# The first unit reordered: left projections lead, layer 0's linear weights turned by VectorE

**Profiler page.** One profiled execution on the slowest core, in us unless ns is written; L12 is line 12 of the kernel. 1 busy time (PEld: TensorE's weight loads), 2 busy tenths in 40 slices (PEclk: granted clock), 3 DMA queues, 4 the chain that ended last, 5 costly groups with the idle time before them and its releaser, 6 DMA issues.

```text
span 825.5 us, 13444 instructions
## 1 busy us (share of the span) xinstructions
PE 811.7 (98%) x4481; PEld 739.7 (90%) x4481; DVE 685.9 (83%) x1376; ACT 496.3 (60%) x899; POOL 408.0 (49%) x403
## 2 busy tenths in 40 slices
PE   9999999999999999999999999999999999999994
PEld 8998899998899998999988999988999989999883
DVE  6786688879888788897879888798887888978886
ACT  5665554757557475564756647575574755637567
POOL 2443464445646445474455645456464454744534
PEclk9999999999999999999999999999999999999997
DMA  8540403303242150422403233142421505123012
GB/s 231 144 104 9 81 14 77 103 21 83 78 90 90 28 129 24 91 90 49 130 11 80 90 76 104 23 83 76 91 90 29 128 23 128 40 48 119 1 39 76
DMA packets 127667, 62.35 MB, mean 76 GB/s; under 512 B 100592, under 2 KB 127344, under 8 KB 127600
## 3 DMA queue, kind: packets, MB, share of 16 engines
q1 hardware_dynamic: 127456, 61.31, 29.1%
q10 hardware_dynamic: 144, 0.20, 0.1%
HBM read 37.88 MB, written 12.58 MB: 61 GB/s over the span
## 4 chain that ended last, share of the span: by engine, by line
PE 98%; DMA 1%; ACT 0%; issue 0%; POOL 0%; POOLq 0%; SPq 0%; DVE 0%
PE ps_n L447 16%; PE ps_n L446 16%; PE ps_n L445 16%; PE ps_v L445 9%; PE ps_v L447 9%; PE ps_v L446 9%; PE ps_u L447 7%; PE ps_u L445 7%; PE ps_u L446 7%; PE ps_c L445 1%; PE ps_c L447 1%; PE ps_c L446 1%; DMA c_sb<-in_L_gnn_W_lin_dram 1%; PE ps_v L487 0%; ACT h_full L746 0%
## 5 line engine op out<-in xcount | busy, mean ns | idle before, releaser
L1473 POOL TENSOR_TENSOR v_lo<-vb,v_hi 128x384 fp32r<-128x384 f32 x127 | 132.3, 1042 | 154.4 <-ACT v_hi L716 154.4
L730 ACT ACTIVATE n_hi<-ps_n 128x512 fp32r<-128x512 f32 x192 | 114.3, 596 | 119.8 <-PE ps_n L447 119.7
L1050 DVE TENSOR_TENSOR n_lo<-ps_n,n_hi 128x512 fp32r<-128x512 f32 x192 | 131.0, 684 | 53.6 <-ACT n_hi L730 52.7
L445 PE MATMUL ps_v<-wlinT_hi,hT_hi 128*128 128x384 f32 x378 | 127.0, 336 | 0.0
L447 PE MATMUL ps_v<-wlinT_hi,hT_lo 128*128 128x384 f32 x378 | 126.8, 335 | 0.0
L446 PE MATMUL ps_v<-wlinT_lo,hT_hi 128*128 128x384 f32 x378 | 126.6, 335 | 0.0
L1486 POOL TENSOR_TENSOR std<-mv,half 128x4 f32<-128x4 f32 x31 | 38.2, 1231 | 163.2 <-DVE mv L1077 163.2
L447 PE MATMUL ps_n<-hT_hi,wL_lo 128*128 128x512 f32 x288 | 112.9, 392 | 0.0
L716 ACT ACTIVATE v_hi<-vb 128x384 fp32r<-128x384 f32 x128 | 66.6, 520 | 77.0 <-DVE vb L1037 76.7
L446 PE MATMUL ps_n<-hT_lo,wL_hi 128*128 128x512 f32 x288 | 112.6, 391 | 0.0
L447 PE MATMUL ps_n<-hT_hi,wR_lo 128*128 128x512 f32 x288 | 112.4, 390 | 0.0
(11 more groups left out here) (171 smaller groups left out, 1889.9 us busy)
## 6 DMA issues: line engine op xcount, KB each, us to landing
x_in<-in_x_dram SPq DMA_DIRECT2D x60, 192.0 KB, 4.0
out_dram<-y_out SPq DMA_DIRECT2D x15, 768.0 KB, 5.6
x_res<-in_x_dram SPq DMA_DIRECT2D x14, 768.0 KB, 5.1
h_full<-c_sb SPq DMA_DIRECT2D x224, 48.0 KB, 2.0
adjT<-in_adj_dram SPq DMA_DIRECT2D x64, 64.0 KB, 3.6
adj_in<-in_adj_dram SPq DMA_DIRECT2D x16, 256.0 KB, 2.9
x_in<-in_x_dram SPq DMA_DIRECT2D x2, 768.0 KB, 4.9
c_sb<-in_L_gnn_W_left_dram SPq DMA_DIRECT2D x2, 576.0 KB, 6.4
```

What stands on the lines that cost most here:

```text
L445: nc.tensor.matmul(dst, s_hi, m_hi, start=first, stop=False)
L730: nc.scalar.activation(n_hi[:, ch, :, side, :], ps_n[o % 3][:, :].rearrange("p (q i) -> p q i", q=G), ACT.Copy).then_inc(act_nhi, 1)
L1050: nc.vector.tensor_tensor(n_lo[:, ch, :, side, :], ps_n[o % 3][:, :].rearrange("p (q i) -> p q i", q=G), n_hi[:, ch, :, side, :].bitcast(F32),
L1473: nc.gpsimd.tensor_tensor(v_lo[n % 2][:, q, 0:H], vb[:, q % 2, :], v_hi[n % 2][:, q, 0:H].bitcast(F32), ALU.subtract)\
```

**Timings so far.**

- median of 3 runs: 827.73 us (827.35 to 829.67)
- the profiled execution: 827.34 us, its span 825.5 us
- TensorE busy: 811.7 us, 98% of the span
- VectorE, ScalarE, GpSimd busy: 83%, 60%, 49%
- chain of waits that ended last: TensorE 98%, DMA 1%
- mean granted TensorE clock: 0.995 of full speed
- TensorE's waits of the first 60 us: 1.1 us for the first constants, 0.5 us for W_lin of layer 0
- first unit, projections 1 to 5 on TensorE: from 15.06 to 25.30 us, 45 matmuls of 512 columns
- first unit, one `values` of nine matmuls: from 13.48 to 15.06 us
- W_lin of layer 0 (576 KB): issued at 1.29 us, landed 4.5 us later
- W_left, W_right of layer 0: issued at 2.33 and 3.69 us, landed 6.4 and 8.7 us later

**Computes.**

```python
for l in range(2):
    m_left  = einsum('bsh,oh->bso', h, W_left[l])
    m_right = einsum('bsh,oh->bso', h, W_right[l])
    u_left  = einsum('bih,bjh->bij', h, m_left)  / sqrt(384)
    u_right = einsum('bih,bjh->bij', h, m_right) / sqrt(384)
    u = u_left * triu(adj, 0) + u_right * triu(adj, 1).T
    e = exp(u) * adj
    attention = e / (sum(e, axis=2) + 1e-10)
    h_lin = einsum('bsh,oh->bso', h, W_lin[l]) + b_lin[l]
    h = relu(layer_norm(attention @ h_lin, ln_a[l], ln_b[l]))
out = layernorm(x + h)
```

**Patch.** All of x for the first unit is loaded first, then layer 0's left weights in three row chunks, the right weights, and W_lin in 32-row blocks. TensorE no longer transposes W_lin; VectorE turns its blocks. The three left projections of the first unit run first, chunk of rows by chunk, into all three banks of `ps_n`; the right ones, the values and the rest follow in a new order. Layer 1's left and right weights are issued by ScalarE, and layer 1's W_lin blocks wait for layer 0's to be split. All units but the first keep their order. Left out below are semaphore declarations, the indices of loops and the same order rewritten for k > 0.

```diff
@@ -224,6 +223,10 @@
                 return max(0, 2 * g - 1)
             return NU - 1 if g == NG - 1 else 2 * g + 2
+        def part_of(k, o):
+
+            return divmod(o, 2) if k else (o % KC, o // KC)
+
         def final_of(k):
...
-            def load_w(i):
-                rows = "(c p) h -> p c h" if i == 0 else "(p c) h -> p c h"
-                sp.dma_start(stage[i], w_src[i].rearrange(rows, p=P)).then_inc(d_w[i], 16)
-
-            def load_wlin_blocks():
+            def load_first_right():
+                sp.dma_start(y_out[:, 0:KC, :], w_right[0].rearrange("(p c) h -> p c h", p=P)).then_inc(d_w[2], 16)
+
+            def load_first_left(c):
+
+                sp.dma_start(c_sb[1][:, c, 0:H], w_left[0].rearrange("(p c) h -> p c h", p=P)[:, c, :])\
+                    .then_inc(d_wleft[c], 16)
+
+            def load_wlin_blocks(l):
...
-                    sp.dma_start(to[32 * a:32 * a + 32], blocks[a]).then_inc(d_w[3], 16)
+                    sp.dma_start(to[32 * a:32 * a + 32], blocks[a]).then_inc(d_w[3 * l], 16)
             def load_x(g):
                 if g >= 2:
@@ -383,15 +386,17 @@
                 sp.dma_start(b_bc[:, l, :], b_lin[l:l + 1].to_broadcast([P, H])).then_inc(d_bias[l], 16)
             load_first_x(0)
-            load_w(0)
             load_first_x(1)
-            load_w(1)
+            for c in range(KC):
+                load_first_left(c)
+            load_first_right()
+            load_wlin_blocks(0)
             load_bias(0)
-            load_w(2)
             load_x(1)
             load_adj_blocks(0)
             load_adj(0)
-            load_wlin_blocks()
+            sp.wait_ge(dve_wlo, 9)
+            load_wlin_blocks(1)
             load_bias(1)
             with nc.allow_non_contiguous_dma(reason="384 words, once"):
                 sp.dma_start(a0_col[:, :], ln_a[0].rearrange("(p c) -> p c", p=P)).then_inc(d_small, 16)
@@ -399,10 +404,6 @@
             sp.dma_start(a1_bc[:, 0:H], ln_a[1:2].to_broadcast([P, H])).then_inc(d_small, 16)
             sp.dma_start(b1_bc[:, :], ln_b[1:2].to_broadcast([P, H])).then_inc(d_small, 16)
-            sp.wait_ge(dve_wlo, 8)
-            load_w(4)
-            sp.wait_ge(dve_wlo, 9)
-            load_w(5)
             load_adj_blocks(1)
@@ -446,15 +447,6 @@
                 nc.tensor.matmul(dst, s_hi, m_lo, start=False, stop=False)
                 return nc.tensor.matmul(dst, s_lo, m_hi, start=False, stop=last)
-            def wlin_transposes():
-
-                pe.wait_ge(d_w[0], 16)
-                for c in range(KC):
-                    for o in range(KC):
-                        last = nc.tensor.transpose(wlin_bank[c][:, o * P:(o + 1) * P],
-                                                   columns(c_sb[0][:, o, 0:H], c), ident[:, :])
-                    last.then_inc(pe_w, 1)
-
             def step(k):
                 this, after, before = k < NU, k < NU - 1, k > 0
                 hb, pb = k % 2, (k + 1) % 2
@@ -465,40 +457,36 @@
                     for c in range(KC):
                         if q == 0:
                             pe.wait_ge(dve_tlo, 3 * (k + 1) + c + 1)
-                        if k == 2 and q == 0:
-                            pe.wait_ge(dve_wlo, 12 + c)
+                        if k in (0, 2) and q == 0:
+                            pe.wait_ge(dve_wlo, (12 if k else 7) + c)
                         last = product3(ps_v[q % 2][:, 0:H],
                                         (hT_hi[hb][:, c, q, :], hT_lo[hb][:, c, q, :],
                                          wlin_hi[layer][:, c, :], wlin_lo[layer][:, c, :]),
                                         c == 0, c == KC - 1)
                     last.then_inc(pe_v, 1)
-                def first_values():
+                def first_left():
                     for c in range(KC):
-                        if c == 1:
-                            for b in range(KC):
-                                x_transposes(b, 1)
-                        pe.wait_ge(dve_tlo, c + 1)
+                        pe.wait_ge(dve_tlo, KC + c + 1)
                         pe.wait_ge(act_whi, c + 1)
-                        for q in range(2):
...
+                                nc.tensor.matmul(ps_n[d][:, :], w_hi[0][0][:, c, d * P:(d + 1) * P],
+                                                 part[0][:, c, :, :],
                                                  start=c == 0 and part is hT_hi, stop=False)
                         pe.wait_ge(dve_wlo, c + 1)
-                        for q in range(2):
-                            last = nc.tensor.matmul(ps_v[q][:, 0:H], hT_hi[0][:, c, q, :], wlin_lo[0][:, c, :],
-                                                    start=False, stop=c == KC - 1)
+                        for d in range(KC):
+                            last = nc.tensor.matmul(ps_n[d][:, :], w_lo[0][0][:, c, d * P:(d + 1) * P],
+                                                    hT_hi[0][:, c, :, :], start=False, stop=c == KC - 1)
                             if c == KC - 1:
-                                last.then_inc(pe_v, 1)
+                                last.then_inc(pe_n, 1)
                 def projection(o):
-                    ch, side = divmod(o, 2)
+                    ch, side = part_of(k, o)
                     if k == 0:
-                        pe.wait_ge(dve_wlo, 4 + o)
...
-                        if o == 0:
-                            pe.wait_ge(dve_tlo, 2 * KC)
+                        pe.wait_ge(dve_wlo, 1 + o)
                     if k == 2 and o < 2:
                         pe.wait_ge(dve_wlo, 10 + side)
                     need(pe, dve_nlo, 6 * k + o - 2)
@@ -511,7 +499,7 @@
                     last.then_inc(pe_n, 1)
                 def scores(q, chunks):
-                    need(pe, dve_nlo, 6 * k + 2 * chunks[-1] + 2)
+                    need(pe, dve_nlo, 6 * k + (2 * chunks[-1] + 2 if k else KC + chunks[-1] + 1))
                     if q % 2 == 0 and chunks[0] == 0:
                         need(pe, dve_um, 2 * (k - 1) + q // 2 + 1)
                     for c in chunks:
@@ -544,10 +532,10 @@
                     if c == 0:
                         pe.wait_ge(d_xa[p], 16)
-                    if p:
-                        pe.wait_ge(dve_tlo, KC)
+                    if p and c == 2:
+                        pe.wait_ge(dve_tlo, 1)
                     for q in (2 * p, 2 * p + 1):
-                        last = nc.tensor.transpose(x_bank[c][:, q * P:(q + 1) * P],
+                        last = nc.tensor.transpose(x_bank[p][c][:, q * P:(q + 1) * P],
                                                    columns(x_in[0][:, q, :], c), ident[:, :])
                     last.then_inc(pe_t, 1)
@@ -575,10 +563,9 @@
                 if k == -1:
                     for c in range(KC):
                         x_transposes(c, 0)
-                    nc.tensor.matmul(ps_v[0][:, 0:P], um[:, 0, 0, 0, :], um[:, 0, 0, 0, :], start=True, stop=True)
-                    wlin_transposes()
-                    for _ in range(2):
-                        nc.tensor.matmul(ps_v[0][:, 0:P], ident[:, :], ident[:, :], start=True, stop=True)
+                    nc.tensor.matmul(ps_u[0][:, 0:P], um[:, 0, 0, 0, :], um[:, 0, 0, 0, :], start=True, stop=True)
+                    for c in range(KC):
+                        x_transposes(c, 1)
                     return
                 if not this:
                     for q in range(G):
@@ -602,27 +589,30 @@
                     values(3)
                     return
                 if k == 0:
-                    first_values()
-                    projection(0)
+                    first_left()
+                    projection(3)
+                    projection(4)
+                    values(0)
+                    values(1)
+                    projection(5)
                     values(2)
                 else:
                     values(0)
                     values(1)
                     values(2)
                     projection(0)
-                if late(k):
-                    values(3)
-                projection(1)
-                if not late(k):
-                    projection(2)
-                if before:
+                    if late(k):
+                        values(3)
+                    projection(1)
+                    if not late(k):
+                        projection(2)
@@ -651,8 +641,8 @@
             def wlin_hi_part(c):
-                act.wait_ge(pe_w, c + 1)
-                split_hi(wlin_hi[0][:, c, :], wlin_bank[c][:, 0:H])
+                act.wait_ge(dve_wt, c + 1)
+                split_hi(in_blocks(wlin_hi[0][:, c, :]), wlin_chunk(c))
             def wlin1_hi_part(c):
...
+            def load_second_w():
+
+                act.wait_ge(dve_wlo, 6)
+                nc.scalar.dma_start(c_sb[1][:, 0:KC, 0:H], w_left[1].rearrange("(p c) h -> p c h", p=P))\
+                    .then_inc(d_w[4], 16)
```

(214 more changed lines are left out.)

1 line of the change is left out of this document (removed).

**Effect.** Change in run time: +0.48%.

| | before | after |
|---|---|---|
| median of 6 runs | 827.58 us | 831.43 us |
| lowest and highest | 827.35 to 829.67 us | 831.00 to 832.43 us |
| the profiled execution, its span | 827.34 us, 825.5 us | 831.0 us, 829.3 us |

The ratio is 1.0048, 95% interval 1.0037 to 1.0058: slower by 3.85 us in the medians and by 3.8 us between the two spans.

The account below looks back on a forecast made before the run. The prediction took TensorE to bound the kernel (98% of the chain of waits). Its terms, 1.0 + 1.7 - 1.2 = +1.5 us (0.2%), gave 829.2 us, range 827.0 to 831.2.

Parts of the forecast that it names:

- first gap: First unit, before the first right projection: TensorE waits for n_high and n_low of a bank just finished; 1.0 us lost.
- second gap: First unit, at values(0): W_lin's first low part from VectorE comes 1.5 to 2 us late, chunks follow slowly; 1.7 us lost.
- the start: First left matmul near 6.7 us, 0.6 us before 7.30; 0.61 us of x transposes leave the unit; gain 1.2 us.
- Later units keep their order, and their loads have slack: Units after the first: order unchanged and loads in time, so they add no term to the sum.

**Why the prediction was wrong.**

Forecast were 829.2 us, in a range of 827.0 to 831.2; measured were 831.43 us. The sum was +1.0 us for a first gap, +1.7 us for a second, -1.2 us for the start, in all +1.5 us; the kernel lost 3.85 us.

**The main cause** is one that the sum did not have. The largest single part of the loss is a third gap of TensorE, a wait of 1.77 us in the second unit, 2.0 us with its restart (the first matmuls behind a wait start further apart). It is a chain over four engines. The values of the first unit's third sample moved behind all six projections; so ScalarE's high part of them, whose input was ready at 30.4 us, came to stand behind its splits of layer 1's weights (28.68 to 32.1 us). GpSimd takes its work in order and waited 6.95 us there for the low part, while the masks behind it could have started at 29.2 us; they started at 33.65 us. VectorE waited 2.87 us for them and TensorE 1.77 us for VectorE. With the masks alone put ahead of that low part on GpSimd, the time was 1.5 us over the kernel before and no longer 3.85 us, and the trace of that kernel has no wait of TensorE in the second unit. The Trainium skill, PSUM — Partial Sum Buffer, section "Engine vs sequencer instructions", says that the queues of ScalarE, VectorE and GpSimd are strictly first in, first out. The trace agrees: GpSimd did nothing for 6.95 us, and from 29.2 us on there was ready work behind the one that waited.

**The failed step** is "Later units keep their order, and their loads have slack", which gave the later units no term in the sum; the second unit lost 2.0 us. The order was kept, and TensorE waited for no load there. But what the first unit hands to the second, the masks, was not followed. The prediction followed two engines beside TensorE and never asked for GpSimd, which was busy for half of the span.

**The first gap** was right. Forecast was that the left projections end nearly together in all three banks, so that the first right one waits 1.0 us for its bank to be read by `n_high` (ScalarE) and `n_low` (VectorE). The wait was 1.05 us, 1.3 us with its restart. With the last row chunk of the left projections computed one bank after the other, no wait was left there, and the time was 1.1 us less. The Trainium skill, Perfetto Trace Analysis, section "Matmuls" of "Optimizing Tensor Performance", says that independent matmul groups should rotate through PSUM banks, so that emptying one overlaps the next group's matmuls. The trace agrees from the other side: three groups that filled their banks in step, with their last matmuls started within 0.5 us, left little to overlap, and TensorE waited 1.05 us.

**The second gap** was right in kind and too large: forecast 1.7 us, measured 1.3 us between the starts, of which 0.93 us were a wait, some 0.2 us slower steps in the first values, and the rest the restart. The low part of W_lin was forecast 1.5 to 2 us late at TensorE and came 0.9 us late. In the trace with W_lin turned earlier on VectorE this gap is gone.

**The start** was wrong. Forecast was 6.7 us for the first left matmul, 0.6 us sooner than the first matmul of before; it was 7.29 us in the trace of the change, and 7.54, 7.16 and 9.04 us in three kernels that differ from it only further on. The first left chunk was reckoned to land at 5.8 us; it landed at 6.1 us, 4.3 us after its issue. What held its split up on ScalarE was the copy of x ahead of it: that came at 6.16 us, and 6.7 us would have needed it by 5.6 us. TensorE did its transposes of the first half of x 0.42 us apart and reached the second half only at 5.73 us. Even where it ran them 0.23 us apart, that copy came at 6.00 us. Only the 0.61 us of transposes moved out of the unit were gained.

So the start gave 0.6 us too little, the first gap cost 0.3 us more than forecast and the second 0.4 us less. These partly cancel, which is luck; with the 2.0 us of the third gap they come to 2.5 us, near the miss of 2.35 us, and most of the miss is the third gap.

With edits against all three gaps the kernel was at 828.03 us, 1.0004 times before (0.9992 to 1.0016, that is 0.7 us under to 1.3 us over). So the new order without its gaps neither gains nor loses anything that these runs can tell; the 0.61 us of the transposes lie inside that interval, and no trace of this kernel near full clock shows whether they are there. With only W_lin turned earlier, one execution at a mean granted clock of 0.995 took 830.31 us and three at 0.990 to 0.992 took 832.99 to 834.79 us. The lower clock would account for most of that difference (an estimate: 812 us of TensorE work at 0.3 to 0.5% less are 2.4 to 4.1 us); why it was lower is open.

**What to carry to other kernels.**

When work is moved within one stage, list for each engine what stands behind the moved item in its queue, down to engines that are half idle, and ask when the next stage needs the last of it: here an item that came 14 us later on GpSimd held up masks that it had nothing to do with. Accumulation groups that are run chunk by chunk all end at once; finish the last chunk group by group, so that their banks come free one after another (here 1.1 us). A load that is moved forward gains only what the slower of its partners allows: here the chunk was there at 6.1 us, and the copy ahead of its split only began at 6.16 us.

**What the runs showed of the hardware.**

- The moment from which TensorE runs the first transposes at the shorter distance differs: pairs started 0.23 us apart from 4.2 us on in one trace of the kernel before, and in the other 0.43 us apart at first. The granted clock reads 1.00 in every one of the first eight microseconds of both traces and of the trace of the change, so that row did not tell it.
- The mean granted clock of one core's program differed between executions of one kernel, from 0.990 to 0.996: with W_lin turned earlier the executions at 0.990 to 0.992 were 2.7 to 4.5 us longer than the one at 0.995, and in the kernel of the change the two at 0.992 were 1.3 to 1.4 us longer than the profiled one at 0.995.
- The landing of an early load moves by over 2 us for the same program up to it: the left chunks landed 4.3 to 4.5 us after issue in the trace of the change and 6.4 to 7.1 us in the run with the masks moved.
- The two mask operations on GpSimd took 1.29 and 1.28 us when VectorE stood idle beside them in the trace of the change, and 1.81 and 1.86 us when it worked without a break (30.99 to 34.6 us, with the masks moved). That VectorE is busy is not enough for it: before, one took 1.30 us while VectorE worked on `n_lo` and then `hT_lo` (26.12 to 27.4 us). Which of its operations cost GpSimd time is not shown.
